# Causal attention: other beats for the small matrix products between the score tiles

**Profile.** One profiled execution on the slowest core, in us unless ns is written; L12 is line 12 of the kernel. 1 busy time (PEld: TensorE's weight loads), 2 busy tenths in 40 slices (PEclk: granted clock), 3 DMA queues, 4 the chain that ended last, 5 costly groups with the idle time before them and its releaser, 6 DMA issues. The chain is left out here.

```text
span 2560.7 us, 42698 instructions
## 1 busy us (share of the span) xinstructions
PE 2333.6 (91%) x14763; PEld 1288.5 (50%) x14763; DVE 1836.3 (72%) x5284; ACT 1464.0 (57%) x3272; POOL 640.8 (25%) x559
## 2 busy tenths in 40 slices
PE   5899999999989999999986999999999987999994
PEld 2344444544444444445443566666666654555552
DVE  4877788787878878887773567676767863477676
ACT  2365676666666667666573466666664223565552
POOL 4100222211212112031121122222212135345613
PEclk8899999999999999999998999999999998999998
DMA  7543544426344453434412000000000003333323
GB/s 131 104 76 48 105 81 80 80 51 109 74 78 79 65 102 75 67 71 73 93 35 73 18 9 10 16 9 17 9 17 9 1 11 102 91 84 89 89 59 91
DMA packets 138565, 159.17 MB, mean 62 GB/s; under 512 B 23218, under 2 KB 108637, under 8 KB 138256
## 3 DMA queue, kind: packets, MB, share of 16 engines
q1 hardware_dynamic: 129136, 141.66, 27.7%
q0 software_dynamic: 9216, 14.78, 3.1%
HBM read 105.18 MB, written 61.74 MB: 65 GB/s over the span
## 5 line engine op out<-in xcount | busy, mean ns | idle before, releaser
L655 ACT ACTIVATE pf<-psT 128x512 f32<-128x512 f32 (+3 forms) x1536 | 671.8, 496 | 388.7 <-PE psT L984 295.7
L751 DVE CUSTOM_DVE_ANT_0 psS<-psS,mask_qk 128x128 f32<-128x128 f32 (+3 forms) x1024 | 495.1, 499 | 206.7 <-PE psS L972 203.7
L972 PE MATMUL psS<-ks,qs 96*128 96x512 bf16 (+3 forms) x1536 | 507.2, 334 | 40.6 <-DVE m L751 22.1
L981 PE MATMUL psT<-qs,ks 99*128 99x512 bf16 (+3 forms) x1536 | 494.4, 330 | 12.6 <-ACT pf L655 11.1
L754 DVE TENSOR_REDUCE m<-psS 128x1 f32<-128x512 f32 x512 | 350.3, 684 | 44.4 <-PE psS L972 41.3
L953 PE MATMUL psO<-pf,vx 128*32 128x512 f32 (+3 forms) x3072 | 294.6, 502 | 0.0
L972 PEld LDWEIGHTS psS<-ks,qs 96*128 96x128 bf16 x1536 | 150.9, 98 | 273.2 <-issue 93.9
L1472 POOL TENSOR_TENSOR l_pn<-l_pr,l_rs 128x1024 f32<-128x1024 f32 x64 | 121.4, 1897 | 549.4 <-DVE l_rs L1684 549.4
L984 PE MATMUL psT<-mask_kq,ident_b 128*128 128x128 bf16 x1024 | 224.8, 222 | 0.0
L981 PEld LDWEIGHTS psT<-qs,ks 99*128 99x128 bf16 x1536 | 151.4, 99 | 121.4 <-ACT pf L655 74.3
L1441 POOL DMA_INDIRECT chosen_scratch<-h_xb,rowT x128 | 129.8, 1014 | 119.3 <-DVE h_xb L1859 73.7
(11 more groups left out here) (283 smaller groups left out, 4081.5 us busy)
## 6 DMA issues: line engine op xcount, KB each, us to landing
qs<-part_scratch SPq DMA_DIRECT2D x192, 128.0 KB, 6.2
ks<-part_scratch SPq DMA_DIRECT2D x192, 128.0 KB, 6.8
part_scratch<-qp SPq DMA_DIRECT2D x32, 384.0 KB, 2.6
part_scratch<-kp SPq DMA_DIRECT2D x32, 384.0 KB, 3.4
kv_mem<-in_L_attn_x_dram SPq DMA_DIRECT2D x8, 1024.0 KB, 12.7
xres<-in_L_attn_x_dram SPq DMA_DIRECT2D x8, 1024.0 KB, 15.6
x_scratch<-xn SPq DMA_DIRECT2D x32, 256.0 KB, 2.1
x_mem<-x_scratch SPq DMA_DIRECT2D x16, 512.0 KB, 3.9
```

Of the source, the lines that this page charges most:

```text
L655: act.activation(pf[:, m % RING, h, 0:w], psT[:, n % 3, 0:w], ACT.Exp, scale=SCALE).then_inc(ex, 1)
L751: v.tensor_tensor_reduce(out=psS[:, ns % 3, 0:w], in0=psS[:, ns % 3, 0:w], in1=mask_qk[:, 512 - w:512], scale=1.0, scalar=-3e38, op0=ALU.a ...
L972: pe.matmul(psS[:, ns % 3, 0:w], qs[g1][0:QK_ROWS, i, P * j:P * j + P], ks[g1][0:QK_ROWS, i, a:a + w], start=True, stop=True).then_inc(sc, 1)
L981: last = pe.matmul(psT[:, n % 3, 0:w], ks[hg][:, i, P * j:P * j + P], qs[hg][:, i, a:a + w], start=True, stop=not diag)
```

**Old kernel.**

| What | Value |
|---|---|
| Time, median of 3 runs | 2560.51 us (2556.45 to 2565.97) |
| Profiled execution | 2562.39 us, span 2560.7 us |
| TensorE matmul busy | 2333.6 us (91%) |
| VectorE busy | 1836.3 us (72%) |
| ScalarE busy | 1464.0 us (57%) |
| GpSimd busy | 640.8 us (25%) |
| Mean granted TensorE clock | 0.974 |

**Computes.**

```python
xn = (x - mu) / jnp.sqrt(var + 1e-06) * ln_g + ln_b
qkv = xn @ w_qkv.T + b_qkv
q, k, v = (qkv[0], qkv[1], qkv[2])          # 8 x 16 heads x 1024 x 16
scores = jnp.einsum('bhqd,bhkd->bhqk', q, k) * scale
scores = jnp.where(causal, scores, -jnp.inf)
probs = jax.nn.softmax(scores / TEMP, axis=-1)
gate = jnp.clip(jax.nn.sigmoid(xn @ w_ent.T + b_ent), 0.1, 2.0)
out = jnp.einsum('bhqk,bhkd->bhqd', probs * gate, v)
x1 = _layernorm(x + (out @ w_out.T + b_out) * 0.1)
# in the second block, per row of x1: s = x1 . routing_token (two tokens)
```

**Change tried.** The beats of the small products are chosen anew. The routing sums on ScalarE come 14 beats behind the output product where they came 11, and the copy of the finished sums into `scol` goes from the end of step `(b, 0)` to beat 3 of step `(b, 1)`, the last batch aside. In the last full step the scaling of the next block's weights goes from beat 60 to 70. In the first step a fill on GpSimd goes from beat 46 to 50.

```diff
-        PJ_SLOT = {0: (23, 28, 33, 39), 1: (9, 15, 20, 26)}
-        AT_SLOT = (48, 51, 55, 58)
-        Y_SLOT = (66, 71, 76, 81)
-        V_SLOT = (40, 44, 49, 55, 65, 71, 76, 81)
+        PJ_SLOT = {0: (22, 27, 32, 41), 1: (9, 15, 20, 26)}
+        AT_SLOT = (49, 52, 55, 58)
+        Y_SLOT = (66, 71, 75, 80)
+        V_SLOT = (41, 45, 50, 54, 67, 71, 76, 80)
         GATE_SLOT, VX0_SLOT, VX1_SLOT = 58, 66, 10
-        OT_SLOT = {0: {45: 3, 61: 0, 89: 1, 92: 2}, 1: {32: 3, 58: 0, 61: 1, 84: 2}}
-        M0_SLOT = {0: 87, 1: 87}
+        OT_SLOT = {0: {46: 3, 62: 0, 89: 1, 93: 2}, 1: {32: 3, 59: 0, 63: 1, 90: 2}}
+        M0_SLOT = {0: 85, 1: 85}
...
-        PARTS_OUT = {0: (35, 45), 1: (22, 33)}
+        PARTS_OUT = {0: (35, 48), 1: (22, 33)}
...
-                    if not mid and (b, hg, n) == (-1, 0, 46):
+                    if not mid and (b, hg, n) == (-1, 0, 50):
...
-                    if f["epi"] and n - 11 in Y_SLOT:
-
-                        k = Y_SLOT.index(n - 11)
+                    if f["epi"] and n - 14 in Y_SLOT:
+
+                        k = Y_SLOT.index(n - 14)
...
-                    if (b, hg, n) == (B - 1, 1, 60):
+                    if (b, hg, n) == (B - 1, 1, 70):
                         local_inputs.fold(v)
                         local_inputs.scales(v, 0)
...
-                    for stage in (13, 5, 3, 2, 7, 9):
+                    if hg == 1 and n == 3 and 1 <= b < B:
+
+                        need(v, s_dot, 2 * ROUTES * 4 * b)
+                        for route in range(ROUTES):
+                            v.tensor_copy(scol[:, route, NT * (b - 1):NT * b], sr[:, route, :]).then_inc(s_out, 1)
+                    for stage in (14, 5, 3, 2, 7, 9):
...
-                        elif stage == 13:
-                            if k == NT // 2 - 1:
-                                need(v, s_dot, 2 * ROUTES * (e + 1) if b < B else 2 * ROUTES * 4 * (B - 1) + 2 * (k + 1))
-                                need(v, s_last, 2 * NT // 2 if b == B else 0)
-                                at = bass.ds(NT * (b - 1), NT) if mid else slice(NT * (b - 1), NT * b)
+                        elif stage == 14:
+                            if b == B and k == NT // 2 - 1:
+                                need(v, s_dot, 2 * ROUTES * 4 * (B - 1) + 2 * (k + 1))
+                                need(v, s_last, NT)
```

More of the change, by code:

```diff
@@ L843, in step @@
                                 v.bn_aggr(mv2[:, tt, :], stats2[:, tt, :]).then_inc(y_ag, 1)
-                        elif stage == 13:
-                            if k == NT // 2 - 1:
-                                need(v, s_dot, 2 * ROUTES * (e + 1) if b < B else 2 * ROUTES * 4 * (B - 1) + 2 * (k + 1))
-                                need(v, s_last, 2 * NT // 2 if b == B else 0)
-                                at = bass.ds(NT * (b - 1), NT) if mid else slice(NT * (b - 1), NT * b)
+                        elif stage == 14:
+                            if b == B and k == NT // 2 - 1:
+                                need(v, s_dot, 2 * ROUTES * 4 * (B - 1) + 2 * (k + 1))
+                                need(v, s_last, NT)
                                 for route in range(ROUTES):
-                                    v.tensor_copy(scol[:, route, at], sr[:, route, :]).then_inc(s_out, 1)
+                                    v.tensor_copy(scol[:, route, NT * (B - 1):NT * B], sr[:, route, :]).then_inc(s_out, 1)
                         elif stage == 9:
```

**Effect.** Change in run time: +0.72%.

The changed kernel takes 2576.66 us (median of 4 runs, 2574.21 to 2582.12), the kernel before 2558.48 us beside it: a ratio of 1.0072, 95% interval 1.0053 to 1.0091. The profiled execution took 2582.12 us, with a span of 2580.4 us. TensorE's matmuls are busy for 2353.7 us (91%), 20 us more than before, and its idle time in all is the same (226.7 us after 227.1, the span less the busy time); the mean granted clock is 0.965 after 0.974.

What follows compares the result with a forecast made beforehand. It took TensorE as nearly full in the causal stage (93.80 of 100 us busy), its idle time as winnable: 38 us gross, a little over half kept, 2560.5 - 21 = 2539.5 us, 2522 to 2555 in 8 cases of 10.

Steps and rivals of the forecast that it cites:

- TensorE's idle time before the small products is worth winning: Causal stage: small products share one PSUM bank and wait for the previous eviction; four to five beats between them save time.
- 38 counted: Gross us saved in TensorE's waits before small products: 15 of 19.5, and all of 10.3, 7.1, 3.3 and 2.5.
- the 21 counted as kept: A little over half of the 38 us gross, as VectorE gets no time to catch up on row maxima.
- the later sums only spare ScalarE waits: Sums three beats later spare ScalarE waits of 21.9 us in eight steps, reaching TensorE only in part; nothing added.
- the maxima product gives up two beats of some 0.95 us: Maxima product at beat 85 comes two beats behind its VectorE chain's end instead of four; a beat is estimated at 0.95 us.
- The way to a slower kernel: Product at 85 waits 32 us in all, row maxima 15 us more: about 2570 us; slower by over 0.5% 0.05.
- VectorE's lag: In the slower case, VectorE lags up to three beats around beats 80 to 86, delaying the maxima product at 85.

**Why the prediction was wrong.**

**The main cause.** In the second half of each hg = 0 step three moves meet. Two make VectorE late with the maxima: the routing sums at 14 beats behind the output product instead of 11, and the last two output products at 75 and 80 instead of 76 and 81. In step (4, 0) the chain of small VectorE operations that makes the maxima ends 35.3 us behind the start of beat 48, where it ended 30.0 us behind it. The third, the maxima product at 85 instead of 87, has TensorE ask for them earlier. The product then waits 4.0 us for its chain, and the half step grows from 42.0 to 47.6 us (means of seven). With the three put back and every other new beat kept the kernel took 2540.8 us instead of 2576.7; with the three alone on the kernel before (the maxima product moved in the hg = 0 steps only) it took 2590.5 us instead of 2559.2. They cost 36 us with the other new beats and 31 us without them, and the other beats win 18.

**That TensorE's idle time before the small products is worth winning: this held.** The waits of a chunk for the chunk before it fell from 19.5 to 2.8 us, and those of chunks behind values (10.3 us), maxima (3.3 us) and the first values (2.5 us) went; the wait of the maxima behind a projection fell from 7.1 to 3.4 us. That is 36.5 us against 38 counted; 6.1 us came back where values and the transposed output wait for a chunk (3.6 us that were not there, and 6.8 after 4.3). The 18.4 us measured with the three moves out stand against the 21 counted as kept. (One gap was not as told: the chunk that came three beats after the values now comes ten after them, not four to five.)

**That the later sums only spare ScalarE waits: this step failed.** The prediction added nothing for them. The sums read a buffer that GpSimd's next product writes. Three beats later, they kept the second product of the step back: in step (4, 0) it began 29.6 us behind the start of beat 48 (817.55 - 788.0) instead of 25.6 us (809.60 - 784.0), and so ran beside the maxima chain. Three links of VectorE that take 0.18 to 0.19 us each then took 0.45, 1.30 and 0.99 us. ScalarE's wait for GpSimd fell from 21.9 to 9.0 us in eight steps, and GpSimd's wait for ScalarE rose from 3.8 to 44.1 us. With the sums alone put back to 11 beats the maxima product waited 0.8 us instead of 4.0 in the full hg = 0 steps, and the kernel took 2572.1 us.

**That output products one beat earlier cost nothing: this was not looked at.** Their eviction and the normalisation of the one before (0.68 and 0.73 us) passed from behind the chain's last link to ahead of it. With these two products alone put back the kernel took 2555.8 us, 20.8 us less than the whole change.

**That the maxima product gives up two beats of some 0.95 us: this was mis-sized.** A beat is shorter on average, 0.83 us (in the trace of before the 1536 exponentials, one a beat, run from 96.0 to 1367.2 us), and beats are uneven. Between 85 and 87 stands a block of 16 probabilities-times-values products, 1.92 us in that trace. There the product began 3.4 us after its chain ended (817.41 against 814.0). At beat 85 its place is ahead of a score tile that began at 814.64, so that the move gives up 2.8 us of the 3.4 and leaves 0.6 us for a VectorE that the other two moves made later by more.

**The way to a slower kernel was named, and no row weighed it.** It was a wait of the maxima product of about 2 us in 16 steps (32 us) and 15 us more for row maxima, to about 2570 us; slower by over 0.5% had a chance of 0.05. For the first, 38.2 us came: 4.0 us in full hg = 0 steps and 1.1 us in most others. The 15 us did not: the row maxima of the masked tiles took 2.1 us more and those of the other tiles 10.3 us less. That 2570 us lies near the measured 2576.7 is in part luck. VectorE's lag was also taken as given, where two of the moves made it. With the maxima product alone back at 87 the kernel still took 2572.3 us, as TensorE then waited 54.4 us for row maxima; with the sums back at 11 as well, the same move gave 19 us more (2572.1 to 2553.1 us). So the move is worth little while VectorE is late.

**The clock was left out of the sum.** The prediction counts idle time alone. In the profiles TensorE's idle time is the same after the change as before it (226.7 and 227.1 us): the other beats won 22 us of it (204.8 us with the three moves put back), and the three moves took as much back. The profile is 20 us longer by TensorE's busy time (2353.7 after 2333.6 us), at a mean granted clock of 0.965 after 0.974. Around the end of each of the seven waits of 4.0 us the granted clock was at half (0.50 from 823.0 to 824.5 us in step (4, 0)); with the three moves put back it was 1.00 throughout from 104 to 1233 us. In the half step looked at, idle time grew by 3.5 us and busy time by 1.3 us, as the granted clock fell from 0.96 to 0.93; over the seven half steps it is 3.5 and 2.1 us on average. With the maxima and the sums both back it was 1.00 there, and that half took 44.4 us. No run changes the clock by itself, so this part is read from profiles alone.

What is not settled is how the 36 us divide. The maxima product alone gives back 4.4 us, the sums alone 4.6, these two together 23.6, the output products alone 20.8: the shares depend on the order in which they are taken out. TensorE's idle time does divide: 2.9, 8.2 and 11.8 us for the three singly, 22.9 in sum, against 21.9 for all three together. What does not add up is its busy time, that is, the part that goes with the clock: 8.0, 0.3 and 19.0 us singly, 22.4 for maxima product and sums together, 21.1 for all three.

**What to carry to other kernels.**

When a wait of a full engine is to be removed by moving work in time, ask of each moved instruction what its buffer holds back on another engine, and in which order the releasing engine will then do its work; a list of waits shows neither, a timeline of all engines around the new place does. Test a set of moved slots by putting single ones and pairs back: here two that gave 4.4 and 4.6 us alone gave 23.6 us together. Read each result as idle and busy time of the full engine apart: the idle time of single moves added up, the busy time did not. And if a wait only changes its name when one consumer is moved, the producer is late.

**What the runs showed of the hardware.**

Small VectorE operations with two inputs in SBUF stop while GpSimd runs a product on SBUF, for as long as that product lasts: the fourth link of the maxima chain (L710, 128 x 32) took 0.18 to 0.19 us in the last seven hg = 0 steps of the kernel before, with GpSimd's product out of the way, and 1.30 to 1.31 us in the same steps of the changed kernel, beside it; in step (4, 0) it ended at 820.11 us where GpSimd's product ended at 820.06. The first two links (L703 and L705), which have one input, ran beside a product in these steps of the kernel before and clear of it in the changed one, and took 0.20 to 0.22 us in both. The Trainium skill says in "SBUF — State Buffer", section "SBUF: two separate sides", that VectorE and GpSimd share a pair of ports as an exclusive lock, which a VectorE operation with two SBUF inputs contends for against a GpSimd operation that reads SBUF; the one that starts first holds it for its whole instruction. By that rule the small one, starting second, waits for the whole of the large one, and the trace agrees: 1.30 us against a product of about 1.25 us (2.51 us for two).

When TensorE came back from the wait of 4.01 us, at 823.41 us, the granted clock was 0.50 (823.0 to 824.5 us), the lower of its two levels, 1.2 GHz: the next 96 x 512 score tile is recorded with 0.63 us where others in that half step have 0.38.
